# First attention of a four-layer kernel: query products copied from PSUM to SBUF before the dot products

**Profile.** One profiled execution on the slowest core, in us unless ns is written; L12 is line 12 of the kernel. 1 busy time (PEld: TensorE's weight loads), 2 busy tenths in 40 slices (PEclk: granted clock), 3 DMA queues, 4 the chain that ended last, 5 costly groups with the idle time before them and its releaser, 6 DMA issues. The chain is left out here.

```text
span 2316.4 us, 28625 instructions
## 1 busy us (share of the span) xinstructions
PE 1754.9 (76%) x9439; PEld 1060.9 (46%) x9440; DVE 983.8 (42%) x3813; ACT 468.8 (20%) x942; POOL 290.5 (13%) x246
## 2 busy tenths in 40 slices
PE   7888049899288775888699999500799479998498
PEld 4455035455123555455444444400576345665265
DVE  4996352122321134154536664494223233653500
ACT  2011011011112001232224444100011032432210
POOL 2775001000200000000201110002000230000000
PEclk8899559999687787899759999755899788999799
DMA  8200700011300000000401100405333220000001
GB/s 217 67 1 1 250 14 27 19 41 38 134 0 0 1 33 0 1 1 1 126 1 42 38 1 1 148 0 177 109 112 113 75 73 1 2 2 2 37 0 36
DMA packets 72319, 112.58 MB, mean 49 GB/s; under 512 B 7557, under 2 KB 52708, under 8 KB 70212
## 3 DMA queue, kind: packets, MB, share of 16 engines
q1 hardware_dynamic: 52862, 75.89, 10.2%
q10 hardware_dynamic: 15238, 23.60, 3.1%
q0 software_dynamic: 4096, 11.54, 1.6%
HBM read 92.50 MB, written 18.50 MB: 48 GB/s over the span
## 5 line engine op out<-in xcount | busy, mean ns | idle before, releaser
L187 DVE SCALAR_TENSOR_TENSOR resid<-PS,tanh_gates,resid 128x256 f32<-128x256 f32 x96 | 46.4, 483 | 276.9 <-PE PS L2401 119.8
L1912 DVE CUSTOM_DVE_ANT_0 a_junk<-PS,a_masks 128x128 f32<-128x128 f32 (+3 forms) x256 | 115.8, 489 | 111.0 <-PE PS L1788 110.7
L1987 ACT ACTIVATE a_PT<-PS,a_pen_cols 128x512 f32<-128x512 f32 (+3 forms) x256 | 121.0, 524 | 154.7 <-PE PS L1805 154.7
L1788 PE MATMUL PS<-a_KS,a_QS 32*128 32x512 f32 (+3 forms) x512 | 140.9, 543 | 13.7 <-DVE a_neg_max L1912 11.8
L1802 PE MATMUL PS<-a_QS,a_KS 32*128 32x128 f32 (+3 forms) x512 | 116.2, 532 | 0.0
L615 DVE CUSTOM_DVE_ANT_0 a_products<-PS,a_near 128x128 f32<-128x128 f32 x512 | 110.5, 284 | 4.3 <-PE PS L794 4.1
L2229 DVE CUSTOM_DVE_ANT_0 a_junk<-PS,a_masks 128x144 f32<-128x144 f32 x256 | 68.8, 304 | 59.8 <-PE PS L2135 59.4
L1788 PEld LDWEIGHTS PS<-a_KS,a_QS 32*128 32x128 f32 x512 | 60.1, 206 | 73.8 <-DVE a_neg_max L1912 50.2
L2757 POOL DMA_INDIRECT f_c_got<-expert_out,f_place x32 | 31.2, 976 | 441.4 <-PEq L2753 432.3
L2658 PE MATMUL PS<-f_W,f_e_hidT 128*128 x368 | 83.3, 379 | 0.9 <-DVE f_e_hidT L2723 0.9
L2135 PE MATMUL PS<-a_KS,a_QS 32*128 32x144 f32 x512 | 80.8, 343 | 3.7 <-DVE a_neg_max L2229 2.9
(11 more groups left out here) (435 smaller groups left out, 3653.0 us busy)
## 6 DMA issues: line engine op xcount, KB each, us to landing
f_e_brow<-in_L_ffn_b_dram SPq DMA_DIRECT2D x23, 512.0 KB, 4.0
f_e_xr<-expert_in SPq DMA_DIRECT2D x46, 128.0 KB, 2.2
expert_out<-f_e_y SPq DMA_DIRECT2D x46, 128.0 KB, 1.7
a_KS<-in_ctx_key_slots_dram SPq DMA_DIRECT2D x4, 1024.0 KB, 7.2
a_VS<-in_ctx_value_slots_dram SPq DMA_DIRECT2D x4, 1024.0 KB, 10.8
f_W<-in_L_ffn_W_dram SPq DMA_DIRECT2D x4, 1024.0 KB, 15.7
f_W<-in_L_ffn_W_dram ACTq DMA_DIRECT2D x4, 1024.0 KB, 17.6
near_keys<-a_keys SPq DMA_DIRECT2D x12, 256.0 KB
```

The lines of the kernel that those rows point to most:

```text
L1788: pe.matmul(PS[:, i % RING_A, 0:n], QS[r, g, b * S + qt * P:b * S + (qt + 1) * P], KS[r, b % 2, g, 0:n], start=True, stop=True).then_inc(s ...
L1912: dve.tensor_tensor_reduce(junk[:, i % 4, 0:n], PS[:, i % RING_A, 0:n], masks[:, b % 2, qt, 0:n], -1.0, 3e38, ALU.add, ALU.min, neg_max[:, ...
L1987: act.activation(PT[:, u % PT_RING, j, 0:width(kt)], PS[:, BANK_B + j, 0:width(kt)], ACT.Exp, bias=bias).then_inc(s["exped"], 1)
```

**Old kernel.**

- median of 3 runs: 2335.55 us (2324.97 to 2336.89)
- the profiled execution, time: 2318.16 us
- its span: 2316.4 us
- its mean granted TensorE clock: 0.853
- busy over the span: PE, DVE, ACT, POOL: 1754.9, 983.8, 468.8, 290.5 us
- first and last dot product of the first attention, start: 57.5 and 213.0 us

**Computes.**

```python
kv_c = kv @ w_kv_comp
qc = q @ w_q_down
q_nope = (qc @ w_q_up).reshape(b, lq, H, HD)            # H = 16 heads, HD = 64
q_rope = _rope((qc @ w_q_rope).reshape(b, lq, H, R), ...)   # R = 64
k_nope = (kv_c @ w_k_up).reshape(b, lk, H, HD)
k_rope = _rope(kv_c @ w_k_rope, jnp.arange(lk)[None, :])
v = (kv_c @ w_v_up).reshape(b, lk, H, HD)
scores = (einsum('bqhd,bkhd->bhqk', q_nope, k_nope) + einsum('bqhr,bkr->bhqk', q_rope, k_rope)) * scale
good = (k_idx <= q_seg) & (k_idx >= q_seg - 2)
attn = jax.nn.softmax(jnp.where(good[:, None, :, :], scores, neg), axis=-1)
out = jnp.einsum('bhqk,bkhd->bqhd', attn, v).reshape(b, lq, H * HD)
return out @ w_out
...
x = x + jnp.tanh(g_xattn[0]) * _L0_xattn_ref(_layernorm(x, axis=-1), ctx_1024, ...)
```

**Patch.** ScalarE copies each bank of query products to an SBUF tile `q_rows` (one copy of 128 x 512 for each group, one buffer for each of the four groups), and VectorE's dot products read that tile instead of PSUM. TensorE refills a bank once it has been copied, and the copy waits until VectorE is done with the tile of SBUF that it overwrites. In ScalarE's order the copies of the next tile's first three groups stand ahead of a tile's exponential, and the fourth behind it.

```diff
@@ -504,6 +504,7 @@
         top, total = sb("top", [P, 2, H]), sb("total", [P, 2, H])
         unused = sb("products", [P, 2, 4 * FAR, P])
         terms, att = sb("terms", [P, 2, H, FAR, LAT]), sb("att", [P, 2, H, LAT])
+        q_rows = sb("q_rows", [P, GROUPS, 4 * P])
         attT, selfT = sb("attT", [P, 2, H // 2, P]), sb("selfT", [P, 2, P])
 
         XN = ctxT[:, :, :].rearrange("p k t -> p (k t)").rearrange("p (t d) -> p t d", d=D)
@@ -515,7 +516,7 @@
         s = {k: c.sem("a0_" + k) for k in (
             "kc_in", "kr_in", "seg_in", "rot_in", "gates_in", "qr_in", "absorb_in", "qd_in", "built", "kw_made", "placed",
             "padded", "kc_made", "kc_out", "k_made", "lat_out", "meaned", "mean_out", "qw_made", "qw_out", "wvo_made",
-            "wvo_out", "root", "xn_turned", "xnt_out", "qc_made", "qc_out", "q_made", "scored", "exped", "normed",
+            "wvo_out", "root", "xn_turned", "xnt_out", "qc_made", "qc_out", "q_made", "q_copied", "scored", "exped", "normed",
             "weighed", "summed", "attended", "turned_att", "copied_att", "projected", "added", "shifted")}
         ctx_in = [c.sem(f"a0_ctx_in{b}") for b in range(B)]
         x_in = [c.sem(f"a0_x_in{i}") for i in range(2)]
@@ -607,13 +608,13 @@
 
                 def score(t, g):
                     n = GROUPS * t + g
-                    dve.wait_ge(s["q_made"], n + 1)
+                    dve.wait_ge(s["q_copied"], n + 1)
                     if n >= 2:
                         dve.wait_ge(s["scored"], n - 1)
                     for h in range(4):
                         for j in range(1, NEAR):
                             last = dve.tensor_tensor_reduce(
-                                unused[:, n % 2, FAR * h + j - 1, :], PS[:, g, h * P:(h + 1) * P], near[:, t, j, :], 1.0,
+                                unused[:, n % 2, FAR * h + j - 1, :], q_rows[:, g, h * P:(h + 1) * P], near[:, t, j, :], 1.0,
                                 0.0, ALU.mult, ALU.add, scores[:, t % 2, 4 * g + h, j:j + 1])
                     last.then_inc(s["scored"], 1)
 
@@ -790,7 +791,7 @@
                     if t < NT:
                         for g in range(GROUPS):
                             if t >= 1:
-                                pe.wait_ge(s["scored"], GROUPS * (t - 1) + g + 1)
+                                pe.wait_ge(s["q_copied"], GROUPS * (t - 1) + g + 1)
                             pe.matmul(PS[:, g, :], qcT[:, t * P:(t + 1) * P], QW[:, 4 * g:4 * g + 4, :], start=True,
                                       stop=True).then_inc(s["q_made"], 1)
                     if t >= 3:
@@ -849,6 +850,15 @@
                 for b in range(B):
                     act.wait_ge(s["qc_made"], b + 1)
                     act.copy(qcT[:, chunk(b)], PS[0:QLAT, b, :]).then_inc(s["qc_out"], 1)
+                def copy_q(t, g):
+                    n = GROUPS * t + g
+                    act.wait_ge(s["q_made"], n + 1)
+                    if t >= 1:
+                        act.wait_ge(s["scored"], n - GROUPS + 1)
+                    act.copy(q_rows[:, g, :], PS[:, g, :]).then_inc(s["q_copied"], 1)
+
+                for g in range(GROUPS):
+                    copy_q(0, g)
                 for t in range(NT + 3):
                     if t >= 3:
                         u = t - 3
@@ -856,12 +866,17 @@
                         act.copy(selfT[:, u % 2, :], PS[:, 6 + u % 2, D:D + P])
                         act.copy(attT[:, u % 2, :, :].rearrange("p m q -> p (m q)"),
                                  PS[:, 4:6, :].rearrange("p k q -> p (k q)")).then_inc(s["copied_att"], 1)
+                    if t + 1 < NT:
+                        for g in range(GROUPS - 1):
+                            copy_q(t + 1, g)
                     if t < NT:
                         act.wait_ge(s["shifted"], shift_done[t])
                         if t >= 2:
                             act.wait_ge(s["attended"], t - 1)
                         act.activation(probs[:, t % 2, :, :], shifted[:, t % 2, :, :], ACT.Exp,
                                        scale=float(1.0 / np.sqrt(np.float32(HD + HD)))).then_inc(s["exped"], 1)
+                    if t + 1 < NT:
+                        copy_q(t + 1, GROUPS - 1)
 
             @block.gpsimd
             def _(pool):
```

**Effect.** Run time went up by 3.4%.

The changed kernel takes 2406.94 us (median of 4 runs, 2400.07 to 2417.65) against 2330.26 us for the kernel before (median of 4, 2317.96 to 2336.89): a ratio of 1.034, with a 95% interval of 1.027 to 1.041. The change makes it slower by about 77 us. The profiled execution took 2400.07 us, with a span of 2398.3 us and a mean granted TensorE clock of 0.839. Ratios and their intervals, here and in the experiments, leave out executions over 1.5% slower than the fastest of the same kernel, while medians and ranges include them.

The account below looks back on a forecast made before the run. VectorE, busy 151.04 of 156.00 us, was taken to set the pace and to take turns with GpSimd: 110 - 20 - 3 - 4 = 83 us added to 2335.5 gives about 2418 us, between 2396 and 2436.

Parts of the forecast that it names:

- The main cause: In the dot-product stretch: VectorE instructions with two SBUF operands stand until GpSimd's instruction ends, so nearly all VectorE work takes turns.
- The sign of it before the change: Kernel before: a 48-element VectorE operation from SBUF took 2.04 us, ending just behind GpSimd's; a dot product 1.09, not 0.68.
- Dot products not quicker: VectorE's dot products: reading SBUF instead of PSUM should not make them quicker in themselves; from PSUM they take 284 ns.
- The copies fit: ScalarE in the stretch: busy only 18.93 of 156.00 us, so 64 more copies fit with over 2 us for each.
- The sum: Time added to the stretch: 110 - 20 - 3 - 4 = 83 us, starting from GpSimd's 110.25 us busy.
- The 20 us: Small VectorE operations' waits for GpSimd, already paid: 14 us in the penalty's addition, 20 with the subtraction behind it.
- The time that costs nothing: GpSimd's busy time falling on VectorE operations with one SBUF operand, in the stretch: some 3 us taken off.
- the 4 us from TensorE: Dot products' waits for TensorE, 4.1 us in all: about all that freeing the banks earlier can give back.
- Everything behind moves by it: All work behind the stretch shifts by the 83 us, as the last tile's residual comes later.
- The rival: Back-to-back dot products keep pace beside GpSimd, only small operations wait: about 2331 us; chances 0.03 faster, 0.03 same.

**Why the prediction was right.**

The prediction put the time at 2418 us (2396 to 2436) for 83 us more; 2407 us and 77 us came. The mechanism held, and two terms of its sum were mis-sized.

**The main cause, forecast and shown.** In this kernel a VectorE instruction with both operands in SBUF stands still while GpSimd runs a `tensor_tensor` on SBUF. The change turned all 512 dot products into such instructions, and their busy time rose by 100.2 us, from 110.5 to 210.7 us. Practically all of it, 99.6 us, lies in 45 dot products that each stood until a GpSimd operation ended, one for each of GpSimd's 45 `tensor_tensor` operations in the stretch; the median was 280 ns. When GpSimd's two operations per tile were cut to 2 of 16 heads in the changed kernel, GpSimd's busy time in this stretch fell by 76.5 us and that of the dot products by 75.0 us. The same cut left the dot products of the kernel before at 110.6 us, and shortened its stretch by 1.2 us instead of 66.2. The Trainium skill has this in "SBUF — State Buffer", section "Who interferes with whom": a VectorE instruction with two SBUF inputs contends with a GpSimd instruction that reads SBUF. By the same page, section "SBUF: two separate sides", whichever of the two starts first has their shared pair of ports for the whole instruction, and the other is blocked. The trace agrees where GpSimd starts first: a dot product begun at 184.81 us, behind a GpSimd operation of 184.75 to 188.38 us, ended at 188.52. All GpSimd operations here read SBUF, so no run here shows what one that only writes would do.

**The sign of it before the change was read rightly.** The prediction took it from a VectorE operation on 48 elements that lasted 2.04 us beside GpSimd, and from a dot product of another part that lasted 1.09 instead of 0.68 us with both operands in SBUF. The mean of 284 ns for the dot products from PSUM showed the other half: by the timeline 343 of the 512 ran wholly within a GpSimd `tensor_tensor`, and none of them took more than 292 ns.

**Dot products not quicker.** Forecast, and it held: 280 ns at the median from SBUF, 285 from PSUM. From one start to the next it was 213 ns from SBUF and 211 from PSUM at the median, so moving the operand bought nothing even with GpSimd idle.

**The copies fit.** Forecast, with over 2 us of ScalarE's time for each; they took 0.58 us. With the copies made and the dot products still reading PSUM the kernel took 2339 us, a ratio of 1.004 (1.000 to 1.008) to the kernel before, and this stretch took 158.5 us instead of 155.8: they are no large part of the loss.

**The sum.** It took GpSimd's 110 us, less 20 for waits that the small operations paid already, less 3 for GpSimd's time beside VectorE operations with one SBUF operand, less 4 from waits for TensorE. The 20 us measured 20.6: the two operations before the exponential and the scaling behind it fell from 18.8 + 7.8 + 3.7 to 3.3 + 3.3 + 3.1 us, since GpSimd was through before they began. Some luck was in this term. The 2.04 us that it named for the subtraction was one case, and its mean was 490 ns; by the 284 ns that the prediction allowed for each operation, the addition and the subtraction would have had 14 + 3 us of waiting. They run in 208 ns when undisturbed, which made it 20.

Two terms were off. The time that costs nothing is larger: GpSimd was busy 112.7 us in the stretch and the dot products paid 100.2, so 12.5 were free, not 3. They are not time beside other VectorE operations, as the prediction had it: each of the 45 GpSimd operations left some 0.3 us unpaid, as the dot product that it stopped began, in 44 of 45 cases, 0.1 to 0.3 us behind it. And the 4 us from TensorE were not there to be had: 2.7 of the 4.1 us were the wait for the very first query products, ahead of the stretch, where no bank had to be freed. Behind the first dot product VectorE's idle time before dot products fell from 1.6 to 0.6 us. So the sum is 100.2 - 20.6 - 1.0 = about 79 us, which is what the stretch shows (155.8 to 234.4 us). The misses have opposite signs, which is why 83 lies close: GpSimd's busy time grew by 2.4 us, 9.5 more were free, and TensorE gave back 3 less.

The span of the profiled execution grew by 81.9 us. Of the rest 2.5 us are a later first dot product (60.0 instead of 57.5 us); it began at 59.8 us also in the kernel before with GpSimd's work cut, without any copy, so the copies need not be its cause. The measured 77 us is a difference of two medians of four executions; against the 31 later ones of the kernel before (2322.78 us) it would be 84 us.

**Everything behind moves by it.** Forecast, and it held: from the last residual of this attention to the end it was 2080.7 us before (2316.4 - 235.7) and 2082.0 us after (2398.3 - 316.3).

**The rival** was that back-to-back dot products keep their pace beside GpSimd. None did: each of the 45 GpSimd operations in the stretch stopped a dot product, at the latest the second to begin behind its start.

**What to carry to other kernels.**

Before an operand is moved from PSUM to SBUF for VectorE, look in the timeline at what GpSimd does beside it: here, with one operand in PSUM, the two ran at the same time (284 ns for a dot product), and with both in SBUF the dot products took their own 110.5 us plus 100.2 of GpSimd's 112.7. A small two-operand instruction that takes 1 or 2 us and ends with a GpSimd operation is the sign of it, and GpSimd's busy time in the stretch was the upper bound of the price here. A raised mean with an unchanged median says that some instructions wait, and not that all are slower.

**What the runs showed of the hardware that was not expected.**

- The wait is counted as VectorE's busy time, within the instruction: 3.71 us for 128 elements. By busy shares the stretch looks as if VectorE had more work (231.18 of 234.40 us).
- GpSimd's operations grew only slightly, from 2347 to 2476 ns for the second of each tile and not at all for the first (3631 and 3630 ns), while VectorE stood for nearly whole GpSimd operations: here the one with the long instructions lost little.
- Taking 15.7 us of VectorE's busy time out of the stretch of the kernel before, by the cut of GpSimd's work, gave back 1.2 us: VectorE was busy 151 of 156 us, and yet TensorE was close behind, so that VectorE now waited 11.8 us for its projection instead of 0.6.
- The mean granted TensorE clock of the stretch was 0.80 in the changed kernel and 0.95 before, a mixture of its two levels: worked out from these means, 1.2 GHz for about 40% of the stretch instead of 10%, and 2.4 GHz for the rest. The projection's matrix products took 481 instead of 379 ns. TensorE had been busy a smaller share of the stretch (159.0 of 234.4 us against 132.8 of 155.8 us) and had stood still longer between its tiles (69.8 us instead of 21.2 ahead of each tile's first projection product). It cost little here, as VectorE set the pace: behind the first dot product it waited for none of TensorE's work in the stretch.
